# Query transfer in two halves, earlier query selection and a reordered PSUM use in an attention and expert layer

### Which function is being tuned?

```python
def proj(W, b):
    return (hidden_states @ W.T + b).reshape(B, L, NUM_HEADS, HEAD).transpose(0, 2, 1, 3)
q = proj(Wq, bq); k = proj(Wk, bk); v = proj(Wv, bv)
attn = jnp.einsum('bhld,bhrd->bhlr', q, k) * scale
dist = jnp.clip(jnp.arange(L)[None, :] - jnp.arange(L)[:, None], -LEFT, RIGHT) + LEFT
rel = jnp.einsum('bhld,lrd->bhlr', q, dist_emb[dist]) * scale
attn = jax.nn.softmax(attn + rel, axis=-1)
out = jnp.einsum('bhlr,bhrd->bhld', attn, v).transpose(0, 2, 1, 3).reshape(B, L, H) @ Wo.T + bo
...
sel = jnp.argmax(logits, axis=-1); rw = jax.nn.sigmoid(jnp.max(logits, axis=-1))
for e in range(n_exp):
    xs = x * (rw * (sel == e).astype(x.dtype))[:, None]
    out = out + (xs @ w_up[e].T) * jax.nn.silu(xs @ w_gate[e].T) @ w_down[e].T
...
x = x + attention(layernorm(x))
x = x + experts(layernorm(x))
```

### What does the change do?

The store of QP is two DMAs, one for each half, each behind its own copy; R still waits for all of it and is still four DMAs. The queries are selected and copied two exponentials earlier. GpSimd splits QKF's query part first and the key part after it. The turned rows of the second norm use bank BA in place of BC. Half of the keys (groups 2 and 3, in BC) are selected ahead of the expert numbers.

```diff
@@ SyncE
-                    sp.wait_ge(s_qpd[nxt.par], nxt.half(16, 16))
+                    sp.wait_ge(s_qpd[nxt.par], nxt.half(32, 32))
                     for a in range(4):
                         sp.dma_start(R[nxt.par][32 * a:32 * a + 32, :, :, :, :].rearrange(
...
-                    sp.wait_ge(s_qp, nxt2.count(2, 2))
-                    sp.dma_start(turned_q[nxt2.par].rearrange("a p x -> p a x"), QP[...]).then_inc(s_qpd[nxt2.par], 16)
+                    for half in range(2):
+                        sp.wait_ge(s_qp, nxt2.count(2, half + 1))
+                        x = slice(2 * L * half, 2 * L * half + 2 * L)
+                        sp.dma_start(turned_q[nxt2.par].rearrange("a p x -> p a x")[:, :, x],
+                                     QP[...][:, :, x]).then_inc(s_qpd[nxt2.par], 16)
@@ TensorE
-            def keys(bt):
+            def keys(bt, half):
...
+                if half == 1:
+                    pe.wait_ge(s_qk16, bt.count(4, 4))
+                    pe.wait_ge(s_qd, bt.count(2, 2))
+                    select(BC, 1, slice(L, 2 * L), (2, 3), s_selk_full)
+                else:
+                    if (due := bt.by(-1).count(2, 1)) is not None:
+                        pe.wait_ge(s_m16, due)
+                    select(BA, 1, slice(L, 2 * L), (0, 1), s_selk_full)
...
@@ TensorE, x2_turn
-                if (due := bt.by(3).count(2, 2)) is not None:
+                if (due := bt.by(3).count(2, 1)) is not None:
                     pe.wait_ge(s_qd, due)
-                if (due := bt.by(2).count(1, 1)) is not None:
-                    pe.wait_ge(s_v, due)
-                turn(BC, lambda s, t: X2N[:, s, t, :], s_x2t_full)
+                turn(BA, lambda s, t: X2N[:, s, t, :], s_x2t_full)
@@ TensorE, queries
-                    pe.wait_ge(s_qk16, bt.count(2, 2))
+                    pe.wait_ge(s_qk16, bt.count(4, 2))
+                    pe.wait_ge(s_qk, bt.count(3, 3))
                     select(BA, 0, slice(0, L), (0, 1), s_selq_full)
@@ TensorE, order
                 score_chunk(m1, 15)
+                keys(i1, 1)
                 experts(m2)
                 max_turn(i0)
                 pv(m1, 0)
-                keys(i1)
+                keys(i1, 0)
                 keys_far(i1)
...
                 score_chunk(i0, 8)
+                queries(i2, 0)
+                queries(i2, 1)
                 score_chunk(i0, 9)
                 max_chunk(i1, 10)
                 score_chunk(i0, 10)
-                queries(i2, 0)
-                queries(i2, 1)
                 max_chunk(i1, 11)
                 score_chunk(i0, 11)
                 score_chunk(i0, 12)
                 down(m2)
@@ ScalarE, keys
-                for half, bank in enumerate((BA, BC)):
-                    act.wait_ge(s_selk_full, bt.count(2, half + 1))
+                for half, bank in ((1, BC), (0, BA)):
+                    act.wait_ge(s_selk_full, bt.count(2, 2 - half))
@@ GpSimd, qk
-                pool.wait_ge(s_qk, bt.count(3, 3))
+                pool.wait_ge(s_qk, bt.count(3, 1))
...
-                cut(bt, QK16[:, 0, :], QK16[:, 1, :], QKF[:, :], s_qk16, 2, 0)
+                cut(bt, QK16[:, 0, 0:L], QK16[:, 1, 0:L], QKF[:, 0:L], s_qk16, 4, 0)
+                pool.wait_ge(s_qk, bt.count(3, 3))
+                cut(bt, QK16[:, 0, L:NQK], QK16[:, 1, L:NQK], QKF[:, L:NQK], s_qk16, 4, 2)
```

More of the change, by code:

```diff
@@ L351, in step_all @@
                         apart(sp, nxt2)
-                    sp.wait_ge(s_qp, nxt2.count(2, 2))
[L353 to L356, removed]
+                    for half in range(2):
+                        sp.wait_ge(s_qp, nxt2.count(2, half + 1))
+                        apart(sp, nxt2)
+                        x = slice(2 * L * half, 2 * L * half + 2 * L)
+                        sp.dma_start(turned_q[nxt2.par].rearrange("a p x -> p a x")[:, :, x],
+                                     QP[:, :, :].rearrange("p a x -> p (a x)")[:, 0:4 * NG * L].rearrange(
+                                         "p (a x) -> p a x", a=4)[:, :, x]).then_inc(s_qpd[nxt2.par], 16)
             run(sp, step_all)
@@ L441, in keys_far @@
                 select(BB, 1, slice(2 * L, NQK), range(NG), s_self_full)
-            def keys(bt):
+            def keys(bt, half):
                 if not bt.there():
                     return
[L446 to L452, removed]
+                if half == 1:
+                    warm_up("keys", bt)
+                    pe.wait_ge(s_qk16, bt.count(4, 4))
+                    pe.wait_ge(s_qd, bt.count(2, 2))
[4 more added lines that the diff above has]
+                    select(BA, 1, slice(L, 2 * L), (0, 1), s_selk_full)
             def pv(bt, half):
@@ L570, in queries @@
                         pe.wait_ge(s_v, due)
-                    if (due := bt.by(-4).count(1, 1)) is not None:
-                        pe.wait_ge(s_x2t, due)
                     select(BC, 0, slice(0, L), (2, 3), s_selq_full)
@@ L728, in queries @@
                         act.wait_ge(s_z[1 - bt.par], due)
-                    if (due := bt.by(-1).half(16, 16)) is not None:
+                    if (due := bt.by(-1).half(32, 32)) is not None:
                         act.wait_ge(s_qpd[1 - bt.par], due)
@@ L768, in turned_x2 @@
                 act.wait_ge(s_x2t_full, bt.count(1, 1))
-                copy(X2T[:, :, :], turned(BC), ACT.Copy).then_inc(s_x2t, 1)
+                copy(X2T[:, :, :], turned(BA), ACT.Copy).then_inc(s_x2t, 1)
             def turned_h(bt):
@@ L781, in qk @@
                     return
-                if (due := bt.by(-1).count(2, 2)) is not None:
+                if (due := bt.by(-1).count(4, 4)) is not None:
                     act.wait_ge(s_qk16, due)
```

### What does the profiler show before the change?

How to read it: one execution, slowest core, us unless ns; L and a number is a source line. 1 busy time by engine, 2 the same in 40 slices (tenths; PEclk the granted TensorE clock), 3 DMA queues, 4 the chain that set the end, 5 groups by cost and what they waited for, 6 DMA issues and landing times.

```text
span 542.8 us, 19461 instructions
## 1 busy us (share of the span) xinstructions
PE 464.3 (86%) x8190; PEld 387.6 (71%) x8190; DVE 397.0 (73%) x1036; ACT 283.1 (52%) x530; POOL 149.9 (28%) x248
## 2 busy tenths in 40 slices
PE   5677987898897988888888989898988888888787
PEld 2345767788795978687787869696978787777545
DVE  6436547688777887878788878888887878795653
ACT  1324464657283755747483828384756657345210
POOL 3402202233242314142332424241314141213110
PEclk8778998899899899999999999999999999999999
DMA  6154352252506061423426260707061523300000
GB/s 173 58 127 131 68 147 51 101 97 94 115 31 177 2 178 31 144 64 106 103 92 118 74 134 12 197 2 196 14 181 28 158 42 123 75 17 8 11 11 11
DMA packets 38967, 47.51 MB, mean 88 GB/s; under 512 B 7392, under 2 KB 20064, under 8 KB 38880
## 3 DMA queue, kind: packets, MB, share of 16 engines
q1 hardware_dynamic: 35808, 42.07, 29.3%
q10 hardware_dynamic: 3072, 4.20, 3.2%
HBM read 23.05 MB, written 18.87 MB: 77 GB/s over the span
## 4 chain that ended last, share of the span: by engine, by line
PE 61%; DMA 12%; issue 9%; DVE 6%; ACT 4%; SPq 4%; POOL 2%; ACTq 1%; DVEq 0%; POOLq 0%
PE SC L388 9%; PE MX L388 9%; PE MX L395 6%; PE PO L467 6%; PE SC L395 6%; DMA Z<-M 6%; DMA turned_q<-QP 6%; PE MX L370 4%; PE BA L374 2%; PE BA L376 2%; PE BA L375 2%; SPq L326 2%; SPq L335 2%; PE BB L374 2%; PE BB L376 2%
## 5 line engine op out<-in xcount | busy, mean ns | idle before, releaser
L1037 DVE TRANSPOSE_TENSOR_REDUCE MXR<-MX 128x16 f32<-128x512 f32 x256 | 177.3, 708 | 73.1 <-PE MX L395 70.6
L697 ACT ACTIVATE PT<-SC 128x512 f32<-128x512 f32 x256 | 145.7, 597 | 80.6 <-PE SC L395 78.8
L388 PE MATMUL MX<-Z,K 128*128 128x128 f16 x832 | 81.7, 221 | 25.1 <-issue 22.7
L388 PE MATMUL SC<-Z,K 128*128 128x128 f16 x832 | 82.0, 222 | 7.8 <-DMA Z<-M 4.5
L388 PEld LDWEIGHTS MX<-Z,K 128*128 128x128 f16 x832 | 54.4, 99 | 30.7 <-issue 24.8
L395 PE MATMUL SC<-R,TZ 128*128 128x64 f16 x1408 | 71.5, 193 | 0.0
L395 PE MATMUL MX<-R,TZ 128*128 128x64 f16 x1408 | 71.2, 193 | 0.0
L467 PE MATMUL PO<-PT,VS 128*32 128x256 f32 x1024 | 61.9, 382 | 2.6 <-DVE OT L987 2.2
L395 PEld LDWEIGHTS SC<-R,TZ 128*128 128x128 f16 x1408 | 59.6, 98 | 0.0
L395 PEld LDWEIGHTS MX<-R,TZ 128*128 128x128 f16 x1408 | 59.3, 98 | 0.0
L388 PEld LDWEIGHTS SC<-Z,K 128*128 128x128 f16 x832 | 51.2, 98 | 10.7 <-DMA Z<-M 6.0
(11 more groups left out here) (133 smaller groups left out, 1016.8 us busy)
## 6 DMA issues: line engine op xcount, KB each, us to landing
turned_q<-QP SPq DMA_DIRECT2D x16, 1024.0 KB, 6.0
R<-turned_q SPq DMA_DIRECT2D x64, 256.0 KB, 4.7
Z<-QD ACTq DMA_DIRECT2D x64, 64.0 KB, 2.4
XF<-in_x SPq DMA_DIRECT2D x16, 128.0 KB, 4.1
XB<-in_x SPq DMA_DIRECT2D x16, 128.0 KB, 3.7
out<-Y SPq DMA_DIRECT2D x16, 128.0 KB, 1.9
Z<-M SPq DMA_DIRECT2D x64, 2.0 KB, 4.8
WF<-in_w_all SPq DMA_DIRECT2D x1, 768.0 KB, 4.4
```

Of the source, the lines that this page charges most:

```text
L388: last = mm(bank[:, P * g:P * g + P], keys_of, Z[bt.par][:, :, g, QR * lb:QR * lb + QR], start=g == 0, stop=g == NG - 1 and not groups, sk ...
L697: copy(PT[bt.par][:, rt, :, QR * lb:QR * lb + QR], SC[n % 2][:, :].rearrange("p (h l) -> p h l", h=NH), ACT.Exp, scale=SCALE).then_inc(s_e ...
L1037: v.tensor_reduce(MXR[:, rt, :].rearrange("p (j g b) -> p g j b", j=4, b=8)[:, :, :, lb], MX[n % 2][:, :].rearrange("p (h l) -> p h l", l= ...
```

### How fast was the old version?

| | before |
|---|---|
| median of 3 runs | 544.31 us (542.54 to 545.96) |
| profiled execution's own time | 544.58 us |
| its span in the profile | 542.8 us |
| PE busy | 464.3 us (86%) |
| DVE busy | 397.0 us (73%) |
| ACT busy | 283.1 us (52%) |
| POOL busy | 149.9 us (28%) |
| DMA share of 263 to 292 us | 0.40, 101 GB/s |

### Faster or slower?

New time over old: 1.019, so slower.

The changed kernel took 551.93 us (median of 4 runs, 548.77 to 554.93) beside 543.42 us of the kernel before (536.86 to 545.96). The ratio is 1.019, 95% interval 1.0138 to 1.0242: slower, by about 8.5 us, where the prediction said 30 us. The profiled executions have spans of 542.8 and 551.6 us, so they show the difference too. A time here is the median of all executions of a kernel, while a ratio is taken over its fast ones alone, those within 1.5% of its fastest, so the two can differ a little.

A forecast was written before the change was run, and what follows sets the result against it. TensorE leads but waits once a step for R, whose loop stretches by 1.9 us plus 0.4 us for the second store. 14 x 2.3 = 32 us, less 2 us at the start: 544 + 30 = 574 us, range 558 to 585.

The forecast's parts named there:

- The ScalarE term: Both copied halves ahead of exponential 10 on ScalarE start score chunk 12 about 1.9 us later, stretching the whole loop.
- The order of SyncE: QP's store stands behind the result's store in SyncE's order, so an earlier QP saves at most some 0.1 us there.
- R's return: TensorE's small stands removed by bank BA and the earlier half of the keys end in the wait for R anyway.
- The second store: QP's second store costs 0.4 us more a step, about one more issue like the 0.38 us one.
- The start: At the start, where nothing hides the query path, the halves may give back 2 us.
- The count: The cost of 2.3 us a step is paid in all 14 steps that select queries, 32 us.

### Why was the prediction wrong, point by point?

The measured outcome, 551.93 us beside 543.42 (ratio 1.019), has one cause for the loss and several smaller gains against it. The main cause is that the copies of the queries were put ahead of exponentials 9 and 10 on ScalarE. Score chunk 12 on TensorE waits for exponential 10, and now stands 1.48 us for it in each steady step; down, the result, the store of the queries and R follow behind. With only this move taken out of the changed kernel the kernel took 526.07 us (0.968 of before); with only this move made in the kernel before it took 557.59 us (1.026).

- **The ScalarE term was right.** The prediction put the delay of score chunk 12 at 1.9 us a step, from the 2.13 us that a copied half and an exponential take. From the first max chunk to the result's store an undisturbed step takes 14.42 us before and 16.39 us after: 1.97 us.
- **The order of SyncE was read rightly.** The prediction held that an earlier QP saves almost nothing, as its store stands behind the result's. After the change QP was ready at 272.18 us and its stores left at 275.85. With its stores issued ahead of the result's, the changed kernel took 518.62 us (0.956 of before), and TensorE's stand ahead of the first max chunk was gone.
- **The step that failed: R's return was taken as a fixed wall.** The prediction said that the small stands which the bank and the early keys remove end in the wait for R in any case, so it put them at nothing, and it added 0.4 us a step for the second store's issue. From the result's store to the first max chunk it thus expected 0.4 us more; the changed kernel takes 0.6 us less, 13.79 us beside 14.39. R did not hold still. The step of which the prediction read the rows had a short store, 4.88 us, beside a median of 6.0. With only the second norm's turned rows moved to bank BA the kernel took 534.48 us (0.988 of before), and that stretch 13.72 us; the whole store of the queries landed in 5.1 us in the median in place of 6.0. With only the queries moved the stretch was 13.65 us, and the store landed in 4.9 us. TensorE's stand itself was judged rightly: with the bank alone 0.76 of its 0.96 us came back just behind, for ScalarE's copy of the same rows. What moved was the store's landing, and why it moved stays open.
- **The second store was sized about right where it acts.** Made in two in the kernel before, the store lengthened the time from the result's store to the first max chunk from 14.39 to 14.71 us. Made whole in the changed kernel with the queries at their old places, it shortened it from 13.56 to 13.28 us. That is 0.3 us each time, hardly clear of the scatter from step to step. The length of a whole step shows it in the first pair (29.50 us beside 29.21) and not in the second (28.18 beside 28.20), where TensorE stood for the maxima's transfer less often in return.
- **The start was mis-sized.** The prediction gave back 2 us; the first result came 7.25 us sooner. Until there is a result, nothing stands ahead of the store, and the first batches pass one by one through projection, GpSimd, ScalarE, store and R, so each saving counts once per batch. The early queries have no part in it: alone they brought the first result 1.7 us later. The two stores alone brought the first result from 129.63 to 124.65 us, and taking them out of the kernel with late queries moved it from 121.25 to 128.26 us and the time from 526.07 to 532.02 us (0.968 and 0.981 of before).
- **The count was too high.** The cost was multiplied by the 14 steps that select queries. It is paid only where the loop of result, store, R and max chunk is closed, 11 intervals.

With the terms as measured: 11 x (1.98 - 0.60) = 15.2 us (1.98 is the difference of the means, 16.96 and 14.98), less 7.25 us at the start, and 0.9 us at the end, make 8.9 us, where the spans differ by 8.8. The prediction had 14 x 2.3 - 2 = 30 us. Of the 21 us between the two, 11.0 come from the stretch behind the result's store (0.4 us more expected, 0.6 less measured), 6.9 from counting 14 steps in place of 11, and 5.3 from the start; the end and the ScalarE term, each 0.9 us too low, take a little back. The direction and the main mechanism held.

The clock of TensorE is a part of this too. The windows of the changed kernel around one stand ahead of the first max chunk (start:end, length, busy time of each engine; then the granted clock as a share, DMA share and GB/s):

```profile
286.85:289.17 2.32, 0.00 (x1) 0.03 (x1) 0.42 (x1) 0.31 (x1) 1.66 (x3) 1.00 0.78 129
289.17:294.00 4.83, 4.83 (x74) 4.83 (x75) 3.00 (x6) 1.89 (x4) 0.31 (x1) 0.65 0.03 5
294.00:299.00 5.00, 5.00 (x117) 4.93 (x115) 4.33 (x10) 4.36 (x10) 2.71 (x6) 1.00 0.00 0
```

TensorE stood for 2.32 us, and in the 4.83 us behind it the granted clock was 0.65 on average, a mixture of the levels 1.2 and 2.4 GHz; then it was whole again. Such a step takes 17.7 us from the max chunk to the result in place of 16.4, and 5 of the 11 steps after were of that kind (17.5 to 17.8 us), against 2 of the kernel before (16.1 and 15.7 us in place of 14.4). The length of the stand alone does not decide it: behind the longest one, 2.92 us ahead of the max chunk at 353.20 us, the granted clock was 1.00. So a stand costs its own length and, in some steps, 1.1 to 1.7 us more behind it. In the difference of the two kernels this cancels: the three more steps of that kind added 3.3 us, and four steps of before had stood 0.7 to 1.0 us ahead of their scores for the maxima's transfer, 3.2 us of their time, which is gone. In the changed kernel with the stores of the queries issued ahead of the result's, which has no stand there, PEclk is 9 in every slice past the first four. The Trainium skill, "TensorE: Matmul & The Clock Gate", section "HAM oscillation — how this bites in real kernels", tells of a wait for data after which the next work starts at the lower clock; the trace agrees for five of the eleven stands, with the 0.65 above for one of them.

### What carries over to other kernels?

Before moving work earlier on an engine, ask which later piece of another engine waits for what it is put in front of: here a copy that held up no scores behind exponential 10 cost 2 us a step ahead of it, since the scores had only two banks. Check that the earlier result can also leave: its transfer stood behind an unrelated wait in the same issue order, and in the changed kernel exchanging the two took the time from 551.93 to 518.62 us. And divide a pipeline's time into start, steady steps and end before multiplying a cost by a count; the three answered differently to every part of this change.

### What did the hardware show that was not expected?

- Two stores of 512 KB issued one behind the other were hardly dearer than one of 1,024 KB, with twice the packets: from the first issue to that of R 6.1 us beside 5.9 in the kernel before, and 5.2 us beside 5.0 in the changed kernel with the queries at their old places. The Trainium skill, "DMA: Bandwidth & Descriptors", section "Anatomy of one DMA — SWDGE (gpsimd) path", fits a transfer, on GpSimd's path, with 2.0 us plus its bytes over 436 GB/s. That is an estimate of 4.4 us for 1,024 KB and 3.2 us for 512 KB; SyncE's took 6.0 and 3.8 us in the median, before and after, so the trace does not agree; only the first two stores of the kernel before took the 4.4 us.
- The same 1,024 KB store took 4.4 to 6.6 us within one kernel. Its median fell from 6.0 to 5.1 us by a change of a PSUM bank on TensorE, and to 4.9 us with the early queries alone. The rows of the kernel before (issue of the store at 250.70 us and of R at 256.74; at 279.72 and 284.67) show both sizes with the same issues around them, so the cause stays open.
